# Second product two steps behind the first, x awaited behind the branches, dead tiles left out

### What does this kernel compute?

```python
def xattn(h, memory, mask):                      # h = layernorm(x)
    scores = einsum('bsd,bmd->bsm', h, memory) / sqrt(512)
    scores = where(mask[:, None, :], scores, -1e30)
    return where(any(mask), einsum('bsm,bmd->bsd', softmax(scores), memory), 0)

def ffn(h, router_weight, w_in, w_out, bias):    # h = layernorm(x), 2048 rows
    logits = h @ router_weight.T                 # 8 experts
    top_vals, top_idx = top_k(logits, 2)
    gates = scatter(softmax(top_vals), top_idx)
    acc = 0
    for wi, wo, g in zip(w_in, w_out, gates.T):  # wi 2048x512, wo 512x1024
        a, b = split(h @ wi.T, 2)
        acc += g[:, None] * (silu(a) * b @ wo.T)
    return acc + bias

x = x + xattn(layernorm(x), ctx, mask)
x = x + ffn(layernorm(x), router_weight, w_in, w_out, bias)
```

### Which lines change?

Inside the loop `down` now stands two steps behind `up`: `up(p)`, then `down(p - 2)`; after `up(7)` come `down(5)`, two transposes, `down(6)`, two transposes, `down(7)`. The two optional tiles of `down` come after or between the two that are always there. TensorE's wait for `xT` moves from ahead of the branches on the unit's size into each branch's `up`. The word of the next unit is loaded ahead of `down(7)` and kept in a register. ScalarE makes the high part of the next x ahead of its last weight pieces; VectorE moves two and four weight pieces behind the low part of x and behind the scaling. VectorE scales only the live tiles of a unit. GpSimd adds only these; for each dead one it makes an addition of two pieces of 128 elements to a spare row early in the unit, so that the count of additions stays four.

```diff
...
@@ -491,31 +492,44 @@
                     pool.indirect_dma_start(xrows[:, j, :], None, xn_dram,
                                             bass.IndirectOffsetOnAxis(idx[:, j:j + 1], 0)).then_inc(gathered[j], 16)
 
-            def add_y(u, tiles):
-                for j in range(tiles):
-                    pool.wait_ge(y_added, 16 * (NP * u + NP - tiles + j))
-                    pool.sem_inc(order, 1)
-                    pool.wait_ge(y_copied, NP * u + NP - tiles + j + 1)
-                    pool.sem_inc(order, 1)
-                    pool.indirect_dma_start(out, bass.IndirectOffsetOnAxis(idx_to[:, j:j + 1], 0), y_rows[:, j, :], None,
-                                            compute_op=ALU.add).then_inc(y_added, 16)
-
-            def target(j, place, real):
-                with pool.If(real != 0):
-                    pool.tensor_copy(idx_to[:, j:j + 1], target_of[:, bass.ds(place + j, 1)]).then_inc(idx_to_ready, 1)
-                with pool.Else():
-                    pool.tensor_copy(idx_to[:, j:j + 1], spare_i[:]).then_inc(idx_to_ready, 1)
-
             def targets(u, word):
-                place = place_in(pool, word)
-                six, seven = size_bits_in(pool, word)
                 pool.wait_ge(y_added, 16 * NP * u)
                 pool.sem_inc(order, 1)
-                pool.tensor_copy(idx_to[:, 0:2], target_of[:, bass.ds(place, 2)]).then_inc(idx_to_ready, 1)
-                target(2, place, pool.snap(six | seven))
-                target(3, place, seven)
-                pool.wait_ge(idx_to_ready, 3 * u + 1)
+                pool.tensor_copy(idx_to[:], target_of[:, bass.ds(place_in(pool, word), NP)]).then_inc(idx_to_ready, 1)
+                pool.wait_ge(idx_to_ready, u + 1)
                 pool.sem_inc(order, 1)
+
+            def add_tile(u, j, before):
+                pool.wait_ge(y_added, 16 * (NP * u + j) + before)
+                pool.sem_inc(order, 1)
+                pool.wait_ge(y_copied, NP * u + before // 16 + j + 1 if isinstance(u, int) else NP * u + j + 1)
+                pool.sem_inc(order, 1)
+                pool.indirect_dma_start(out, bass.IndirectOffsetOnAxis(idx_to[:, j:j + 1], 0), y_rows[:, j, :], None,
+                                        compute_op=ALU.add).then_inc(y_added, 16)
+
+            def count_tile(u, before):
+                pool.wait_ge(y_added, 16 * NP * u + before)
+                pool.sem_inc(order, 1)
+                pool.indirect_dma_start(out_parts, bass.IndirectOffsetOnAxis(spare_part[0:2, :], 0), ones[0:2, :], None,
+                                        compute_op=ALU.add).then_inc(y_added, 16)
+
+            def dead_in(word):
+                return pool.snap((3 * ((word >> 2) & 3) + 2) & 3)
+
+            def count_dead(u, dead):
+                with pool.If(dead != 0):
+                    count_tile(u, 0)
+                with pool.If(dead == 2):
+                    count_tile(u, 16)
+
+            def add_y(u, dead):
+                before = pool.snap(16 * dead)
+                for j in range(2):
+                    add_tile(u, j, before)
+                with pool.If(dead != 2):
+                    add_tile(u, 2, before)
+                with pool.If(dead == 0):
+                    add_tile(u, 3, before)
 
             pool.wait_ge(lead_known, 1)
             pool.wait_ge(out_based[0], 16)
@@ -543,7 +557,8 @@
                 wout_lo(CHUNKS - 1, k, 0)
             pool.tensor_copy(idx_to[:, 0:2], target_of[:, 0:2]).then_inc(idx_to_ready, 1)
             pool.wait_ge(idx_to_ready, 1)
-            add_y(0, 2)
+            for j in range(2):
+                add_tile(0, j, 16 * (NP - 2))
             pool.wait_ge(plan_ready, 1)
             with pool.Fori(1, UNITS) as u:
                 now = unit_word(pool, u)
@@ -556,7 +571,10 @@
                             for k in range(KS):
                                 wout_lo(c, k, next_e)
                     targets(u, now)
-                    add_y(u, NP)
+                    dead = dead_in(now)
+                    count_dead(u, dead)
+                    add_y(u, dead)
+                    pool.sem_inc(order, 1)
             used = pool.snap(pool.value_load(in_use[0:1, 0:1], min_val=E, max_val=UNITS))
             for j in range(NP):
                 pool.wait_ge(gathered[j], pool.snap(rows_in(used, j)))
@@ -710,16 +728,15 @@
 
             def up_waits(u, p, e):
                 c = p // KS
-                if p == 0:
-                    pe.wait_ge(xT_ready, NP * u + NP)
-                    pe.sem_inc(order, 1)
                 if p % KS == 0:
                     pe.wait_ge(win_ready[c], 4 * e + 4)
                     pe.sem_inc(order, 1)
                 pe.wait_ge(g_done, FB * u + p + 1)
 
-            def up(p, blocks):
+            def up(p, blocks, x_at):
                 c, s = divmod(p, KS)
+                if p == 0:
+                    pe.wait_ge(xT_ready, x_at)
                 cols = blocks * BLOCK
                 for half in range(2):
                     m = 0
...
@@ -799,35 +816,43 @@
             last_down(2, lead=True)
 
             pe.wait_ge(plan_ready, 1)
+            word = pe.alloc_register("word")
+            pe.reg_mov(word, unit_word(pe, 1))
             with pe.Fori(1, UNITS) as u:
-                now = unit_word(pe, u)
+                now = pe.snap(pe.compute_val(word) + 0)
                 with pe.If(live_in(pe, now) != 0):
                     e = expert_in(pe, now)
                     six, seven = size_bits_in(pe, now)
                     over_four = pe.snap(six | seven)
-                    for p in range(FB + 1):
-                        if p < FB:
-                            up_waits(u, p, e)
-                            with pe.If(seven != 0):
-                                up(p, 7)
+                    x_at = pe.snap(NP * u + NP)
+
+                    def inner_down(p):
+                        down_waits(u, p, e)
+                        down(p, 0)
+                        with pe.If(over_four != 0):
+                            down(p, 2)
+                        with pe.If(seven != 0):
+                            down(p, 3, EDGE - 3 * P)
+                        down(p, 1).then_inc(y_part, 1)
+
+                    for p in range(FB):
+                        up_waits(u, p, e)
+                        with pe.If(seven != 0):
+                            up(p, 7, x_at)
+                        with pe.Else():
+                            with pe.If(six != 0):
+                                up(p, 6, x_at)
                             with pe.Else():
-                                with pe.If(six != 0):
-                                    up(p, 6)
-                                with pe.Else():
-                                    up(p, 4)
-                                pe.sem_inc(order, 1)
-                        if p == FB - 1:
-                            x_turn(u + 1, js=range(2))
-                        elif p == FB:
-                            x_turn(u + 1, js=range(2, NP))
-                        if 0 < p < FB:
-                            down_waits(u, p - 1, e)
-                            with pe.If(seven != 0):
-                                down(p - 1, 3, EDGE - 3 * P)
-                            with pe.If(over_four != 0):
-                                down(p - 1, 2)
-                            down(p - 1, 0)
-                            down(p - 1, 1).then_inc(y_part, 1)
+                                up(p, 4, x_at)
+                            pe.sem_inc(order, 1)
+                        if p >= 2 and p < FB - 1:
+                            inner_down(p - 2)
+                    for p in range(FB - 1 - 2, FB - 2):
+                        inner_down(p)
+                    x_turn(u + 1, js=range(2))
+                    inner_down(FB - 2)
+                    x_turn(u + 1, js=range(2, NP))
+                    pe.reg_mov(word, unit_word(pe, u + 1))
                     down_waits(u, FB - 1, e)
                     with pe.If(seven != 0):
                         last_down(4)
@@ -1004,12 +1029,13 @@
                 for p in range(FB):
                     silu(u, p)
                     g_hi(u, p)
+                    if p == FB - 1:
+                        x_hi(u + 1)
                     if next_e is not None and p >= KS:
                         for i in range(2):
                             win_split(u, p // KS - 1, p % KS * 2 + i, next_e)
                     if next_e is not None and p > KS:
                         wout_split(u, (p - 1) // KS - 1, (p - 1) % KS, next_e)
-                x_hi(u + 1)
                 if next_e is not None:
                     for i in range(4):
                         win_split(u, CHUNKS - 1, i, next_e)
...
@@ -1425,30 +1451,43 @@
                 dve.tensor_tensor(gT[p % 2][:, LO, 0:cols], gated[p % 2][:, 0:cols], gT[p % 2][:, HI, 0:cols], ALU.subtract).then_inc(gT_ready, 1)
 
             def y_out(u, tiles=NP):
```

(39 more changed lines are left out.)

### What did one profiled run look like?

One profiled execution on the slowest core, in us unless ns is written; L12 is line 12 of the kernel. 1 busy time (PEld: TensorE's weight loads), 2 busy tenths in 40 slices (PEclk: granted clock), 3 DMA queues, 4 the chain that ended last, 5 costly groups with the idle time before them and its releaser, 6 DMA issues.

```text
span 887.9 us, 15122 instructions
## 1 busy us (share of the span) xinstructions
PE 792.3 (89%) x4380; PEld 712.9 (80%) x4381; DVE 442.5 (50%) x848; ACT 312.6 (35%) x588; POOL 298.8 (34%) x294
## 2 busy tenths in 40 slices
PE   5999998978699999889999999999999889898950
PEld 5778876867698998889888899888998879888940
DVE  4886758787435315664633622335315663465130
ACT  2544523641135213443513512135213443353110
POOL 4435333423212422444333331322322543244211
PEclk9999988998799999999999999999999999999985
DMA  8524432248324522555455341343522653321512
GB/s 284 194 81 148 171 119 96 73 166 303 73 81 144 130 60 27 187 178 136 138 127 178 138 79 43 42 125 118 130 60 35 194 169 76 38 58 24 72 15 32
DMA packets 33915, 100.78 MB, mean 114 GB/s; under 512 B 5920, under 2 KB 5920, under 8 KB 29792
## 3 DMA queue, kind: packets, MB, share of 16 engines
q1 hardware_dynamic: 21184, 68.51, 21.7%
q0 software_dynamic: 12704, 31.95, 19.0%
HBM read 78.62 MB, written 21.82 MB: 113 GB/s over the span
## 4 chain that ended last, share of the span: by engine, by line
PE 71%; DVE 12%; issue 5%; DMA 3%; ACT 2%; DVEq 0%; POOL 0%; ACTq 0%; POOLq 0%; SPq 0%
PE bank L729 43%; PE bank L747 19%; PE bank L623 3%; PE bank L581 2%; PE bank L606 2%; DVE turned L1425 2%; DMA out<-resid,idx_to 2%; DVE turned L1405 1%; DMA raw_in<-w_in 1%; DVE wout L1215 1%; PE bank L638 1%; DVE resid L1148 1%; DVE resid L1421 1%; DVE bn L1152 1%; DVE bn L1076 0%
## 5 line engine op out<-in xcount | busy, mean ns | idle before, releaser
L729 PE MATMUL bank<-turned,win 128*128 128x384 f32 (+2 forms) x2496 | 420.8, 326 | 23.9 <-issue 23.9
L729 PEld LDWEIGHTS bank<-turned,win 128*128 128x128 f32 x2496 | 404.2, 195 | 41.4 <-issue 29.4
L747 PE MATMUL bank<-wout,turned 128*128 128x512 f32 (+1 forms) x864 | 223.6, 402 | 10.5 <-DVE turned L1425 7.4
L1421 DVE TENSOR_TENSOR resid<-bank,resid 128x448 f32<-128x448 f32 (+1 forms) x104 | 63.3, 609 | 280.4 <-PE bank L729 276.0
L747 PEld LDWEIGHTS bank<-wout,turned 128*128 128x128 f32 (+1 forms) x864 | 157.4, 188 | 44.3 <-issue 10.9
L500 POOL DMA_INDIRECT out<-resid,idx_to x50 | 80.4, 1608 | 271.6 <-DMA out<-resid,idx_to 142.3
L984 ACT ACTIVATE turned<-resid 128x448 fp32r<-128x448 f32 (+1 forms) x104 | 58.9, 566 | 238.9 <-DVE resid L1421 238.9
L476 POOL TENSOR_TENSOR wout<-raw_out,wout 128x512 fp32r<-128x512 f32 x64 | 86.9, 1376 | 164.6 <-ACT wout L1001 143.7
L976 ACT ACTIVATE resid<-bank 128x448 f32<-128x448 f32 (+1 forms) x104 | 55.2, 531 | 193.0 <-PE bank L729 192.6
L1425 DVE TENSOR_TENSOR turned<-resid,turned 128x448 fp32r<-128x448 f32 (+1 forms) x104 | 75.3, 724 | 72.6 <-ACT turned L984 72.6
L1399 DVE TENSOR_TENSOR win<-raw_in,win 128x512 fp32r<-128x512 f32 x112 | 74.5, 711 | 0.3
(11 more groups left out here) (202 smaller groups left out, 486.6 us busy)
## 6 DMA issues: line engine op xcount, KB each, us to landing
raw_in<-w_in SPq DMA_DIRECT2D x32, 1024.0 KB, 5.4
raw_out<-w_out SPq DMA_DIRECT2D x32, 512.0 KB, 3.5
raw_in<-ctx_cols SPq DMA_DIRECT2D x4, 1024.0 KB, 6.2
raw_in<-ctx_rows SPq DMA_DIRECT2D x4, 1024.0 KB, 6.0
out<-resid POOLq DMA_DIRECT2D x4, 1024.0 KB, 5.1
xn_rows<-raw_out SPq DMA_DIRECT2D x14, 256.0 KB, 2.1
resid<-x SPq DMA_DIRECT2D x1, 2048.0 KB, 11.1
resid<-x SPq DMA_DIRECT2D x2, 512.0 KB, 4.0
```

Of the source, the lines that this page charges most:

```text
L729: mm = pe.matmul(b_h[p % 2][half][:, 0:cols], win[:, w, c, at_f:at_f + P], xT[:, v, k, 0:cols], start=(m == 0), stop=(m == 3 * KD - 1))
L747: mm = pe.matmul(b_y[j][0:lanes, :], gT[p % 2][:, v, j * P:j * P + lanes], wout[:, w, c, s * D:(s + 1) * D], start=(p == 0 and m == 0), st ...
L1421: dve.tensor_tensor(gated[p % 2][:, 0:cols], b_h[p % 2][1][:, 0:cols], silus[p % 2][:, 0:cols], ALU.mult).then_inc(g_done, 1)
```

### What were the times without the change?

| | before |
|---|---|
| time, median of 3 | 887.42 us |
| profiled execution: time / span | 889.6 / 887.9 us |
| mean granted TensorE clock | 0.948 |
| PE busy | 792.3 us (89%) |
| DVE / ACT / POOL busy | 442.5 / 312.6 / 298.8 us |
| L729 (`up`) matmuls x2496 | 420.8 us busy, 23.9 us idle before, on issue |
| L747 (`down`) matmuls x864 | 223.6 us busy, 10.5 us idle before |
| chain that ended last | PE 71%, DVE 12%, issue 5%, DMA 3% |
| 232 to 850 us: PE busy, clock | 591.08 of 618 us, 0.98 |
| 850 to 888 us: PE busy, clock | 5.98 of 38 us, 0.64 |

### Did it help?

Faster: a run takes 3.5% less time than it did.

The changed kernel took 855.15 us (median of 4, 854.93 to 856.43) against 886.46 us before (median of 4, 884.86 to 888.13): a ratio of 0.965, with an interval of 0.9627 to 0.9672. That is 31.3 us faster.

A forecast was written before the change was run, and what follows sets the result against it. TensorE was taken to bound the loop, busy 591 of 618 us, with only serial additions behind it. Gains of 10 + 6 + 12 + 6 = 34 us, less 3, gave about 31: 856 us, 8 times in 10 between 848 and 866.

The forecast's parts named there:

- the ends of units: Eleven gaps between units, 17.1 us: about 7 us to remain, 10 us won, plus 6 us from matmuls slowed behind long gaps.
- the distance: Inside units: second product two steps behind removes three stalls, 7.4 us, and some 5 us of slower matmuls: 12 us won.
- the dead tiles: End of the kernel: four serial additions, 6.0 us apart; the last unit has 6 blocks, so one falls: 6 us won.
- a new collision: VectorE and GpSimd: some new collision gives perhaps 3 us of the 34 us back.
- The early load: Between units: about 0.6 us a gap remains, partly as a new gap at the load ahead of the last second product.
- way to 895 us: Early load empties TensorE's queue 2 us or more per unit, clock falls, 42 us lost; chance of slower 0.04.
- The wait behind the branches: At long gaps between units x is late and 1.55 us of branches follow it; the wait moves behind them.

### Why the prediction came out at the right time, with two of its terms wrong

The main cause of the 31.3 us is that dead tiles are no longer added and that the second product runs two steps behind the first. A kernel with these two alone took 859.7 us against 885.9 us, 26.2 of the 31.3 us. In the kernel before, GpSimd's late burst of weight subtractions held a VectorE subtraction that the second product needed, and TensorE stood still for it three times, 7.4 us; the first part takes the burst away, and the second lets TensorE work past such a hold. The ends of units (early word, x waited for behind the branches and made earlier) add the last 5 us or so: by the ratios to the kernel before on the same chip, 0.9713 and 0.965, it is 5.6 us, by the medians 4.6, and the two intervals nearly touch.

**The total.** 856 us was predicted, 855.15 us measured. The sum was 10 + 6 for the ends of units, 12 for the distance, 6 for the dead tiles, less 3 for a new collision. Two terms were mis-sized in opposite directions: the ends gave about 5 us in place of 16, the dead tiles 14.7 in place of 6. They cancelled by luck, and the total hides it.

**The ends of units: the step that failed.** The forecast was 10 us of the 17.1 us in eleven gaps, and 6 us of matmuls slowed behind them. The gaps themselves closed better than that, to 0.8 us. But a gap was not lost time for VectorE: it used it to finish the weight pieces and the scaling, and the gated product of step 0 comes only behind these. With the gaps closed TensorE waited for that product instead, 9.3 us in six waits of up to 3.7 us. A new hold is the larger part of it: in the kernel before, VectorE's last four weight pieces took 2.48 or 2.49 us at each of these boundaries, in the changed kernel, beside GpSimd's three subtractions, 4.66 to 5.77 us, and with the dead tiles out and two steps of distance but the ends left as they were, 2.49 us again. So the changed ends bring the hold. Its excess of 2.2 to 3.3 us is longer than five of the six waits; taking it off each wait leaves some 1.6 us of the 9.3, an estimate that no run has tested. With only the ends changed the gaps fell from 17.1 to 3.5 us, the waits of the second product rose from 9.5 to 27.4 us, and the kernel took 889.5 us against 883.7, so it was slower by 5.8 us. With the dead tiles out and one step of distance they gave nothing either (ratio 0.9846 with them, 0.9832 without). On top of the other two parts the ends are worth 5 us in place of 16. The allowance of 3 us for a new collision of VectorE and GpSimd named this cost and put it at a third of the 9.3 us of waits.

**The early load.** About 0.6 us a gap was expected to stay, partly at the load ahead of the last second product. No second product waits in the loop of the changed kernel. With the word loaded at the top of the loop again four gaps grew by 0.4 to 0.6 us and the kernel took 856.7 us; its executions, 853.9 to 858.8 us, lie on both sides of 855.15, so a gain in time is not shown. The forecast's way to 895 us, that the load empties TensorE's queue for 2 us in each unit, did not come about: no such gap is in the loop.

**The wait behind the branches.** The reading that the branches pass behind the arrival of x was right: with the wait put back ahead of them the gaps grew again by 10.7 us. Only 3.3 us of time came with them (858.5 us; 5.7 us by the ratios), since the waits for the late product fell from 9.3 to 1.8 us.

**The distance.** 12 us were forecast from three stalls of 7.4 us and some 5 us of slower matmuls behind them. Alone it measured 11.3 us (872.4 against 883.7 us). There VectorE's subtraction was still held for up to 4.2 us, and TensorE waited 0.3 us for it. This term was right in its mechanism and nearly in its size. In the changed kernel the distance does a different job: with the second product put back to one step the kernel took 871.2 us, 16 us more by the medians and 17 by the ratios, and all seven waits (15.7 us) stood at the first second product of a unit, none where the three stalls had been.

**The dead tiles: mis-sized.** The forecast priced only the one addition at the end, at 6 us; the end of the span did shrink by 6.3. Alone the dead tiles gave 14.7 us (869.0 against 883.7 us). GpSimd adds the tiles in series, 5.6 to 6.0 us from one to the next, and only then gathers the next rows and subtracts weights. Four additions put it three weight subtractions behind, and their burst of 3.76 us held VectorE's 0.63 us subtraction to 4.70 us, which stalled TensorE for 2.64 us. With two or three additions in that place the burst was gone, that subtraction took 1.55 us at most, and all three stalls were gone. The same kernel also scales two or three tiles on VectorE in place of four; that the additions did it is read from GpSimd's timelines, and the two were not run apart. An engine that is busy for 34% of the span set TensorE's stalls by when it came free.

**Why two parts that remove the same stalls still add up.** By the medians it is 14.7 and 11.3 us alone and 26.2 together, and some 6 us of the former are the end of the kernel. In the profiled loops it is 11.9 and 13.8 us alone and 20.5 together; the long profiled execution of the kernel before enters both single differences and can be some 3 of the missing 5.2 us. Added to the dead tiles, the distance drops four gaps of 0.4 to 0.6 us inside units, and the three longest gaps between units shrink from 3.0 to 3.2 us to 2.2 to 2.4, which neither part does alone. At the first of these ScalarE begins its four copies of the next x 0.90 us before the last transpose ends, against 0.19 us before it with the dead tiles alone, and 0.45 us behind it with the distance alone, where GpSimd's burst still held VectorE's subtraction to 2.21 us. So the gap seems to shrink because the last gated products are out of ScalarE's way sooner, and to do so only where no hold delays them; this is read from one boundary.

**The hold on VectorE.** The Trainium skill (SBUF — State Buffer, "SBUF: two separate sides") calls the port pair that VectorE and GpSimd share an exclusive lock, not a split of bandwidth, taken by a VectorE operation with two SBUF inputs against a GpSimd operation that reads SBUF. The trace agrees that VectorE is stopped and not merely slowed: 0.63 us becomes 4.70 us beside GpSimd's burst of three subtractions, and ends 0.49 us behind the burst. The hold lasted over all three of GpSimd's instructions, not over one. VectorE's four weight pieces, 2.48 us alone, took 4.69 us beside three of GpSimd's, and 4.42 us when they were moved ahead of the scaling.

### What carries over to other kernels?

A gap of the bounding engine may be the time in which another engine catches up: before pricing its closing, look at what the helper engines do in that gap and what the next wait is for; here closing 13.6 us of gaps made the kernel 5.8 us slower by itself, gave nothing beside the dead tiles, and was worth about 5 us once the consumer ran two steps behind as well. Work whose result is thrown away can cost more than its own time when it stands ahead of useful work in a serial queue: dead additions of some 6 us each put GpSimd's burst beside the VectorE operation that TensorE waited for. When several parts of a change attack the same waits, run each alone and the sum; a total that comes out right says little about the terms.

### What was not expected of the hardware?

- A register load of the unit's word by TensorE's sequencer, at the top of the loop and not ahead of the last product, lengthened four of eleven boundaries by 0.4 to 0.6 us and the others not at all, less than half of the 1.55 us that pass at the branches between the arrival of x and the first matmul.
- A gap of the same length does not always cost clock. In the kernel before, behind a gap of 1.77 us, the first 48 matmuls of a unit of 4 blocks took 7.51 us at a mean granted clock of 0.77, in place of 6.01 us at 1.00. With the dead tiles out and two steps of distance, a gap of 1.81 us left the first 72 at 8.90 us and 1.00, the time they take behind one of 1.12 us, while a gap of 2.43 us made them 10.39 us at 0.84.
- Whether VectorE's four weight pieces stand ahead of the scaling or behind it, they meet GpSimd's and take 4.4 to 5.8 us in place of 2.5. The order ahead of the scaling was still the shorter in the profiled loop, 592.6 against 595.8 us, where spans are good to some 3 us; its waits for the gated product are 5.7 us in place of 9.3.
